# Decays in three banks, the rest of the gelus of z under the scan, two chunks' first products and a third front under the scan, and 4 KB reload runs

## The diff under test

- The decays use three banks instead of two, so a decay may be written two scans ahead and not one.
- Ahead of the scan the gelus of z for chunks 1 to 3 are left out: z is copied out of its banks, and one block of three gelus with its two table loads stands before the decay of step 8. The first broadcasts of B, the first rows of C and the first decays wait for single chunks and not for all four.
- The first products of the shared MLP of chunks 0 and 1 are computed inside the scan, one a step for four steps each, into a bank of their own; ScalarE copies them to a buffer and takes their gelus after the scan.
- The front of chunk 2 (residual, statistics, norm, transposes, routing up to the chosen experts) moves from behind the scan into its last chunk. The sends inside the scan become 13 instead of 11, one a step in runs of five.
- back_sb is laid out by chunk, and the row numbers with it, so that a partition's run in the reload is 4 KB and not 2 KB.

```diff
+EARLY = 2
+Z_STEP = 8
...
-        back = sb("back_sb", [P, TOPK, TILES, D])
-
-
-        u = back[:, 0, :, :].rearrange("p t c -> p (t c)")
+        back = sb("back_sb", [P, NCH, TOPK, CH])
+
+
+        u = back[:, :, 0, :]
         y = u
         z = rows[:, 1, :, 0:D]
-        dt_low = sb("dt_low", [RANK + 1, N])
-        delta = back[:, 1, :, :].rearrange("p t c -> p (t c)")
+        h_pre = sb("h_pre", [P, EARLY, KH, CH])
+        dt_low = h_pre[0:RANK + 1, 0, :, :].rearrange("p k c -> p (k c)")
+        c_rows = h_pre[0:2 * STATES, 1, :, :].rearrange("p k c -> p (k c)")
+        delta = back[:, :, 1, :]
...
-        B_BANK, DECAY_BANK, SUM_BANK = (0, 1), (3, 6), (4, 5)
+        B_BANK, DECAY_BANK, SUM_BANK = (0, 1), (6, 2, 3), (4, 5)
         LATE_ROUTE_BANK = 7
-        EARLY = 2
+        PRE_BANK = 7
...
-                back_rows = back_dram.rearrange("(p k t) c -> p k (t c)", k=TOPK, p=P)
+                back_rows = back_dram.rearrange("(p q r) c -> p q (r c)", q=NCH, p=P)
                 for q in range(NCH):
-                    sp.dma_start(back[:, :, q * TPC:(q + 1) * TPC, :].rearrange("p k t c -> p k (t c)"),
-                                 back_rows[:, :, q * CH:(q + 1) * CH]).then_inc(back_in[q], 16)
-
-            def save_c():
-                for c in range(NCH):
-                    cs = slice(c * CH, (c + 1) * CH)
-                    sp.wait_ge(c_rows_ok, c + 1)
-                    sp.dma_start(c_dram[:, cs], c_rows[STATES:, cs]).then_inc(c_saved, 16)
+                    sp.dma_start(back[:, q, :, :].rearrange("p k c -> p (k c)"), back_rows[:, q, :]).then_inc(back_in[q], 16)
...
             def spread_c(c, n, s):
-                if s == 0:
-                    sp.wait_ge(c_saved, 16 * NCH)
-                    sp.wait_ge(max_ok, NCH)
+                if s == 4:
+                    save_c(3)
+                if n == 0:
+                    sp.wait_ge(c_saved[c], 16)
+                if s < 4:
+                    sp.wait_ge(max_ok, s + 1)
...
-                    if c in (1, 2) and n == 8:
+                    if c and n == 8:
                         inverse_deviation(2, c - 1)
-                    if c == 2 and n >= 10 and n % 2 == 0:
-                        send(1, 0, (n - 10) // 2)
-                    if c == 3 and n in (0, 2, 4, 6, 8):
-                        send(1, 0, 3 + n // 2)
-                    if c == 3 and n in (10, 12, 14):
-                        send(1, 1, (n - 10) // 2)
+                    if c == 2 and n >= 11:
+                        send(1, 0, n - 11)
+                    if c == 3 and n in (0, 2, 4):
+                        send(1, 0, 5 + n // 2)
+                    if c == 3 and n >= 11:
+                        send(1, 1, n - 11)
...
-                send(1, 1, 3)
-                inverse_deviation(2, 2)
-                send(1, 1, 4)
-                send(1, 1, 5)
+                for j in range(5, TOPK * TPC):
+                    send(1, 1, j)
+                send(1, 2, 0)
                 inverse_deviation(2, 3)
-                send(1, 1, 6)
-                send(1, 1, 7)
-                for q in (2, 3):
-                    for j in range(TOPK * TPC):
-                        send(1, q, j)
+                for j in range(1, TOPK * TPC):
+                    send(1, 2, j)
+                for j in range(TOPK * TPC):
+                    send(1, 3, j)
...
+            def shared_pre(q, ks=range(KH)):
+                for k in ks:
+                    act.wait_ge(pre_ok, q * KH + k + 1)
+                    nc.scalar.activation(h_s[:, q % 2, k, :], h_pre[:, q, k, :], ACT.Gelu_apprx_tanh,
+                                         bias=vec[:, k:k + 1]).then_inc(hs_ok, 1)
...
                 copy_z(1)
+                copy_c(2)
                 act.preload_act_table_set("natural_log")
                 for c in range(NCH):
                     act.wait_ge(exp_ok, c + 1)
                     nc.scalar.activation(sp_ln[:, c, :], sp_exp[:, c, :], ACT.Ln, bias=1.0).then_inc(ln_ok, 1)
-                act.preload_act_table_set("gelu_and_others")
-                gelu_copied_z(1)
-                gelu_z(2)
-                gelu_z(3)
+                    if c == 1:
+                        copy_z(2)
                 act.preload_act_table_set("exp_and_others")
-                act.wait_ge(z_conv, NCH)
                 act.wait_ge(a_neg_ok, 1)
...
+                def rest_of_z():
+                    act.preload_act_table_set("gelu_and_others")
+                    for q in range(1, NCH):
+                        gelu_copied_z(q)
+                    act.preload_act_table_set("exp_and_others")
+
+                def copy_pre(q, k):
+                    if q and k == 0:
+                        act.wait_ge(c_saved[NCH - 1], 16)
+                    act.wait_ge(pre_ps, q * KH + k + 1)
+                    nc.scalar.activation(h_pre[:, q, k, :], bank[PRE_BANK][:, :], ACT.Copy).then_inc(pre_ok, 1)
 
                 def late(q, at):
-                    if at == 12:
+                    if at == 13:
                         apply(2, q)
-                    if at == 14:
+                    if at == 15:
                         turn(2, q)
-                    if at == 15:
+                    if at == 16:
                         second_rows(1, q)
-                    if at == 18:
+                    if at == 19:
                         tangent(1, q)
+                    if 19 <= at < 19 + KH:
+                        copy_pre(q, at - 19)
+
+                def last_in_scan(n):
+                    if n == 12:
+                        apply(2, 2)
+                    if n == 14:
+                        turn(2, 2)
 
                 def decays(c, n, s):
-                    if c and n == 3:
+                    if s == Z_STEP:
+                        rest_of_z()
+                    if c and n == 4:
                         copy_y(c - 1)
                     for q in range(EARLY):
                         late(q, s - STATES * (q + 1))
-                    if s >= 2:
-                        act.wait_ge(scanned, s - 1)
+                    if c == NCH - 1:
+                        last_in_scan(n)
+                    if s == 0:
+                        act.wait_ge(max_ok, 3)
+                    elif s == 1:
+                        act.wait_ge(z_conv, 3)
+                    elif s == 2:
+                        copy_z(3)
+                        act.wait_ge(z_conv, 4)
+                        copy_c(3)
                     else:
-                        act.wait_ge(max_ok, NCH)
+                        act.wait_ge(scanned, s - 2)
                     if n == 0:
                         act.wait_ge(delta_pool if c else delta_ok, max(c, 1))
-                    nc.scalar.activation(bank[DECAY_BANK[s % 2]][:, :], delta[:, c * CH:(c + 1) * CH], ACT.Exp,
+                    nc.scalar.activation(bank[DECAY_BANK[s % 3]][:, :], delta[:, c, :], ACT.Exp,
                                          scale=a_neg[:, n:n + 1]).then_inc(decay_ok, 1)
 
                 scan_steps(decays)
                 act.preload_act_table_set("gelu_apprx_tanh_and_others")
-                act.wait_ge(seen_ok, STEPS - 1)
-                shared(1, 0, (0,))
+                tangent(1, 2)
+                act.wait_ge(seen_ok, STEPS - STATES + 2 * KH)
+                shared_pre(0, (0, 1))
+                second_rows(1, 2)
                 copy_y(3)
-                act.wait_ge(seen_ok, STEPS)
-                shared(1, 0, (1,))
-                apply(2, 2)
-                shared(1, 0, (2,))
-                turn(2, 2)
-                shared(1, 0, (3,))
-                second_rows(1, 2)
+                shared_pre(0, (2, 3))
+                shared_pre(1, (0, 1))
                 apply(2, 3)
-                shared(1, 1, (0,))
+                shared_pre(1, (2,))
                 turn(2, 3)
-                tangent(1, 2)
-                shared(1, 1, (1,))
+                shared_pre(1, (3,))
                 second_rows(1, 3)
-                shared(1, 1, (2,))
+                shared(1, 2, (0, 1))
                 tangent(1, 3)
-                shared(1, 1, (3,))
-                shared(1, 2)
+                shared(1, 2, (2, 3))
                 shared(1, 3)
...
+                def last_in_scan(n):
+                    if n == 5:
+                        add_mamba(2)
+                    if n == 6:
+                        spread(2, 2)
+                    if n == 7:
+                        gathered(2, 2)
+                    if n == 9:
+                        scale(2, 2)
+                    if n == 13:
+                        choose(2, (0,))
+                    if n == 14:
+                        choose(2, (1,))
+                    if n == 15:
+                        choose(2, (2, 3))
...
                     if s + 1 < STEPS:
                         drives(s + 1)
                     dve.wait_ge(driven, s + 1)
                     dve.wait_ge(decay_ok, s + 1)
```

(121 more changed lines are left out.)

26 lines of the change are left out of this document (13 added, 13 removed).

## What the kernel has to compute

```python
x = x + 0.5 * ffn(layernorm(x))
x = x + mamba(layernorm(x))
x = x + 0.5 * ffn(layernorm(x))

# ffn(x): a shared MLP 128 -> 512 -> 128 and the top 2 of 8 expert MLPs of the same shape
shared = gelu_tanh(x @ Wfc_s + bfc_s) @ Wproj_s + bproj_s
p, i = top_k(softmax(x @ Wr), 2);  gate = p / sum(p)
routed = sum over e of gate[:, e] * (gelu_tanh(x @ Wfc[e] + bfc[e]) @ Wproj[e] + bproj[e])

# mamba(x), width 128, 16 states
xc, z = split(x @ W_in);  u = gelu(conv4(xc) + b_x);  z = gelu(conv4(z) + b_z)
dt, B, C = split(u @ W_xproj);  delta = softplus(dt @ W_dt + b_dt)
h_t = exp(delta_t * A) * h_{t-1} + delta_t * B_t * u_t      # for each of 128 channels, 16 states
y_t = sum over states of h_t * C_t + u_t * D
out = concat(y, z) @ W_out
```

## The kernel as it stood

| what | value |
|---|---|
| time, median of 3 runs | 467.35 us (467.23 to 468.15) |
| profiled execution, its own time | 469.54 us |
| span of that profile | 467.8 us |
| mean granted TensorE clock | 0.91 |
| busy over the span | PE 372.8, VectorE 295.7, GpSimd 252.8, ScalarE 212.1 us |
| first and last scan instruction start | 201.4 and 326.6 us |
| last send starts, its rows have landed | 361.3 us, 368.5 us |
| PE's last product of the shared MLP ends, first tile of the experts starts | 367.5, 371.2 us |
| back_sb reload, 4 DMAs of 512 KB | landing after a median of 6.2 us |

### Profiler output for the unedited kernel

The page is one execution under the profiler, slowest core; times in us unless marked ns, Lnnn a source line. Parts: engine busy times, 40 slices in busy tenths (PEclk is TensorE's granted clock), DMA queues, the critical chain, the costliest instruction groups (busy, mean ns, idle before and its releaser), DMA issues. The chain is left out here.

```text
span 467.8 us, 8275 instructions
## 1 busy us (share of the span) xinstructions
PE 372.8 (80%) x2191; PEld 262.4 (56%) x2192; DVE 295.7 (63%) x836; ACT 212.1 (45%) x519; POOL 252.8 (54%) x256
## 2 busy tenths in 40 slices
PE   2889849999992198787888867878889799999940
PEld 2737649989992132222232322422466699899940
DVE  6769104434441967689999999999665144444424
ACT  3343216546652267953435325334544056556520
POOL 5578714545543300469866667887757035555540
PEclk9989959999998589959998997997999899999995
DMA  8613624667752300063544443673014626767708
GB/s 237 194 62 116 202 63 109 175 201 204 192 173 67 123 0 8 25 135 138 162 150 115 135 121 110 145 152 115 24 47 113 214 78 180 204 195 189 214 10 268
DMA packets 48257, 62.71 MB, mean 134 GB/s; under 512 B 7282, under 2 KB 24456, under 8 KB 48224
## 3 DMA queue, kind: packets, MB, share of 16 engines
q1 hardware_dynamic: 43536, 53.85, 41.6%
q0 software_dynamic: 4544, 8.47, 5.1%
q10 hardware_dynamic: 144, 0.00, 0.0%
HBM read 51.60 MB, written 11.62 MB: 135 GB/s over the span
## 5 line engine op out<-in xcount | busy, mean ns | idle before, releaser
L645 ACT ACTIVATE place<-bank,place 128x128 f32<-128x128 f32 x312 | 88.9, 368 | 91.0 <-PE bank L1324 91.0
L494 POOL DMA_INDIRECT back<-slot_y,slot_x x78 | 76.5, 980 | 98.5 <-DVE slot_y L1003 79.2
L543 POOL TENSOR_TENSOR place<-place 128x512 f32<-128x512 f32 x64 | 80.8, 1272 | 31.2 <-DVE place L1157 29.2
L1434 PE MATMUL bank<-place,ident 128*128 128x512 f32 x128 | 78.0, 696 | 10.6 <-POOL place L543 10.5
L1324 PE MATMUL bank<-place 128*128 128x128 f32 x624 | 85.7, 283 | 0.0
L1339 PE MATMUL bank<-wproj,place 128*128 x624 | 84.1, 278 | 1.7 <-ACT place L645 0.9
L1157 DVE TENSOR_TENSOR_SCAN place<-bank,place 128x512 f32<-128x512 f32 x64 | 80.4, 1257 | 0.0
L1324 PEld LDWEIGHTS bank<-place 128*128 128x128 f32 x624 | 79.0, 199 | 0.4 <-DVE place L991 0.3
L476 POOL DMA_INDIRECT slots<-rows,slot x64 | 65.8, 1028 | 24.0 <-issue 16.0
L1339 PEld LDWEIGHTS bank<-wproj,place 128*128 128x128 f32 x624 | 76.6, 193 | 3.2 <-issue 2.9
L781 ACT ACTIVATE bank<-back_sb,a_neg 128x512 f32<-128x512 f32 x64 | 44.1, 691 | 69.5 <-DVE place L1157 69.5
(11 more groups left out here) (145 smaller groups left out, 402.4 us busy)
## 6 DMA issues: line engine op xcount, KB each, us to landing
place<-in_L_ffn_Wfc_b_dram SPq DMA_DIRECT2D x78, 258.0 KB, 3.3
place<-c_rows_dram SPq DMA_DIRECT2D x64, 256.0 KB, 3.4
slot_x<-slots SPq DMA_DIRECT2D x78, 65.0 KB, 2.6
back_sb<-back SPq DMA_DIRECT2D x8, 512.0 KB, 6.2
back<-slot_y,slot_x POOLq DMA_INDIRECT x78, 3.4
slots<-pad_rows SPq DMA_DIRECT2D x16, 65.0 KB
xres<-_attn_hidden_states_dram SPq DMA_DIRECT2D x4, 256.0 KB, 3.7
slots<-rows,slot POOLq DMA_INDIRECT x64
```

Of the source, the lines that this page charges most:

```text
L494: pool.indirect_dma_start(out=back_dram[:, :], out_offset=bass.IndirectOffsetOnAxis(ap=slot_x[:, r, ID:ID + 1].bitcast(I32), axis=0), in_= ...
L543: pool.tensor_tensor(seen[:, s % 4, :], state[:, n, :], c_sb[:, s % 4, :], ALU.mult).then_inc(seen_ok, 1)
L645: ins = nc.scalar.activation(slot_h[:, r % NEAR, h, :], bank[FC_BANK[r % NEAR]][:, h * P:(h + 1) * P], ACT.Gelu_apprx_tanh, bias=slot_w[:, ...
L1434: nc.tensor.matmul(bank[SUM_BANK[c % 2]][:, :], ident[:, :], seen[:, s % 4, :], start=False, stop=(n == STATES - 1)).then_inc(summed, 1)
```

## A guess before measuring

VectorE was taken to pace the scan, GpSimd's sends the part behind it. Terms -2.8 + 4 + 0.7 + 2.5 - 5 - 0.6 = -1.2 us gave 466.1 us, range 461.5 to 470.

## On the chip

The kernel now needs 1.5% more time.

The changed kernel took 475.38 us (median of 4 runs, 474.46 to 476.63), the kernel before 467.75 us (467.23 to 470.85): a ratio of 1.0151, 95% interval 1.0100 to 1.0202. It became slower by 5 to 9 us, where 1.2 us of gain had been forecast. The profiled executions are nearer to each other, 474.46 against 469.54 us, with spans of 472.7 and 467.8 us, so the two traces have 4.9 us of it to explain.

A forecast was written before the change was run, and what follows sets the result against it.

The forecast's parts named there:

- VectorE sets the pace, and a third bank speeds no step: Inside the scan: VectorE has almost no idle time, so a third decay bank only lets ScalarE carry the gelus.
- The start, -2.8 us: Ahead of the scan: without three gelus and another load, the first decay starts near 198, the scan 2.8 us earlier.
- The block of three gelus and two table loads inside the scan, +0.7 us: Inside the scan: the gelu block on ScalarE may stall VectorE for 0.7 us.
- The front of chunk 2 inside the scan, +4 us: Inside the scan: the front of chunk 2 brings about 4 us of VectorE work.
- Stalls from early products and runs of sends, +2.5 us: In the scan: eight first products on a busy PE and sends in fives on a busy GpSimd cost 2.5 us.
- The way to the slower side that the prediction named: Loaded scan steps: PE and GpSimd over two steps behind, B broadcasts late, VectorE stalls 6 us, not 2.5; about 470 us.
- The part behind the scan, -5 us: GpSimd's sends are the path; chunk 2's slot wait goes, two sends fewer remain, chunk 3's slots may come last; 5 us gained.
- That the products taken from PE are worth nothing of their own behind the scan: Behind the scan: products PE no longer does there let it keep up, but give no gain of their own.
- The reload, -0.3 us at each of two places: The two reloads, where VectorE idles 7.69 us before the first add, gain about 0.3 us each.

## Looking back

### Why the prediction was wrong

**The main cause.** VectorE sets the pace of the scan and was idle for only 0.5 us of it, and the change put more onto it, and in its way, than the part behind the scan gave back. The scan takes 137.1 us instead of 126.5. The part from its end to the first tile of the experts takes 41.8 us instead of 42.6, since a serial list of reads and transfers on the SP queue, which had 2.6 us to spare, now ends it. With the third front, the early products and the runs of sends all put back, so that only the new start and the reload remain, the kernel takes 465.49 us, a ratio of 0.990 to the kernel before, against 475.38 us and 1.015 for the full change.

**VectorE sets the pace, and a third bank speeds no step: right.** The scans and drives took 79.3 and 40.5 us, where it had been 79.1 and 41.2 with one drive more, and with the start alone the scan was 126.6 us against 126.5.

**The start, -2.8 us: right, a little small.** It was 3.8 us in the profile of the full change and 3.2 us with the start alone; in the eight traces with the new start the first scan lies between 196.0 and 198.9 us, before it was at 201.4. Three gelus and one table load no longer stand ahead of the first decay, and PE's first broadcast of B, which had waited 3.23 us for the last of these gelus, no longer waits for it. How much each of the two gives was not separated.

**The block of three gelus and two table loads inside the scan, +0.7 us: right, a little large.** It costs VectorE one wait for a decay, 0.38 us.

**The front of chunk 2 inside the scan, +4 us: about right.** Its plain work is some 3.3 us of VectorE, an estimate from the durations. Putting the front back behind the scan takes 5.3 us off the scan, as with it go a hold of 1.2 us (the margin, the difference of the two highest logits, took 1.36 us instead of 0.14) and 1.1 us of idle time.

**Stalls from early products and runs of sends, +2.5 us: the size failed, it is 5.6 us.** The way to the slower side that the prediction named, 6 us of stalls and 470 us, was the better size, though it blamed late broadcasts of B, and of these the waits show only 0.2 us. Putting the sends back to every other step gives 3.8 us of scan and brings the ratio to the kernel before from 1.015 to 1.004 (471.54 us); taking the early products out gives 1.8 us of scan, all of it VectorE's wait for the ranks, products on PE that number the rows of each expert. What was missed is how the sends reach VectorE. With a send in each of five steps GpSimd falls behind and does its products with the rows of C in pairs without a gap, and VectorE's small instructions with both inputs in SBUF, or conversions and tensor-scalars from SBUF, are held until GpSimd's product ends: the marks of the chosen experts and their sum took 1.87 and 1.88 us instead of 0.27 and 0.16. These holds, with that of the margin, come to 4.7 us in the profile of the full change, and all of them are gone with the sends put back; 3.8 us of that came back, the rest went to a longer hold at the gates and to waits for PE. The Trainium skill, on its page "SBUF — State Buffer", section "Who interferes with whom", states this as an exclusive lock on the pair of ports that VectorE and GpSimd share, taken by VectorE instructions with two SBUF inputs or in a 2-port mode, while one with at most one SBUF input and outside those modes doesn't contend. The traces agree: the scan (1.27 us) and the drive (0.66 us), each with one input from a bank, run beside products of 1.27 us at their usual length, and no instruction of the other kind lies inside a product in any of the ten traces.

**The part behind the scan, -5 us: this is the step that failed most; it is -0.8 us.** The prediction took GpSimd's sends for the path and saw that the slots of chunk 3 might come last, but it did not look for the next chain behind the sends. The sends did move, and by more than was forecast: the last one starts 31.7 us behind the scan's end (366.36 - 334.69) instead of 34.7 (362.60 - 327.90), and has landed 34.5 us behind it instead of 40.6. But the loads of the experts' rows also stand behind a serial list of the SP queue that begins with the counts of chunk 3, the number of rows for each expert, and lasts 17.6 us: eight reads of an address with a padding transfer each, and eight loads of weights between two reads of the plan. The counts come 21.1 us behind the scan's end, before it was 20.4, since chunk 3's own chain (last product, output, norm, transposes, routing, ranks) wasn't touched. From the first load to the first tile it is 3.1 us, before it was 2.0. So the part takes 21.1 + 17.6 + 3.1 = 41.8 us. In the kernel before it took 20.4 + 17.6 + 2.6 + 2.0 = 42.6, where the 2.6 us are the list's wait for the last send, and no more than that could come back without a shorter or an earlier list. Lengthening the list by two small transfers made the distance from counts to first tile 2.2 us longer in the changed kernel and 0.4 us in the kernel before.

The forecast had no term for the first load of rows, which takes 1.1 us longer until its transpose. It took 1.9 and 2.0 us in the two kernels in which the queue had waited 2.6 us for the sends, and 2.5 to 3.1 us in the other eight. There the loads of weights, of 256 KB each, had been issued 2 us before it and not nearly 5; whether they slow it was not tested.

That the products taken from PE are worth nothing of their own behind the scan was not shown. Put back behind it, they made that part 2.7 us longer, with the counts 3.3 us later; but in the kernel with only the new start the same products stand there in another order of PE's list, and the counts come at 20.4 us. So it is their place in the list that counts. Doing the routing of chunk 3 earlier on PE did not shorten the part (42.8 us): the routing products took 1.88 us instead of 0.96 and the 16 shared products behind them 3.76 instead of 2.03, both at a granted clock of 0.50, where it had been 1.00.

**The reload, -0.3 us at each of two places.** About right. In the two profiles VectorE's idle time before its first add of the reloaded results is 6.99 us instead of 7.69 at the end, and 7.64 instead of 7.62 after the first ffn, but it differs by as much between executions. Over the eight traces with the new layout the means are 7.27 and 7.25 us, over the two with the old one 7.63 and 7.62, so each reload gave nearly 0.4 us. No run tried the layout by itself, and the rest of the 1.1 us from the first tile to the end is not resolved: that stretch takes 95.9 to 97.4 us with the new layout and 97.2 and 97.4 with the old.

With the measured terms the sum is -3.8 + 10.6 - 0.8 - 1.1 = +4.9 us for the two profiles. The medians are 7.6 us apart and the ratio gives 7.1 us; the profiled execution of the kernel before, 469.54 us, was above its median, so 2 to 3 us of the difference are not in these two traces.

### What to carry to other kernels

- Where one engine is saturated, moving work under it is paid in full; before one expects it back behind the stage, the chain that ends that stage must be followed to the second and third candidate, queue lists of small reads and transfers among them. Here the spare time of the next chain, 2.6 us, was the upper bound of the gain, and most of it went to a later start of that chain (0.7 us) and a slower first load (1.1 us).
- When an engine shows no idle time and still got slower, compare the durations of its small instructions with another execution of the same line: a VectorE shown as busy hid holds of 1.2 to 1.7 us each.
- A bundle of changes can hide a good part: the start alone was worth 1.0% (0.5 to 1.5%).

### What the runs showed of the hardware that was not expected

- VectorE instructions of 0.14 to 0.27 us with both inputs in SBUF took 1.36 to 1.88 us when GpSimd's tensor products of 1.25 us ran back to back; two products in a row held one of them through both.
- Inside a GpSimd product, MAX8 and index searches (0.16 us each), the statistics of the norm (0.28 us) and instructions with an input from a bank ran at their usual length.
- On the SP queue a read of an address and its transfer took 1.1 us per piece, and reading eight plan entries 1.7 to 1.9 us; with eight weight loads this made 17.6 us of serial time, to 0.1 us, in the five kernels where nothing else held the queue up.
- The eight routing products took 0.96 us at a granted clock of 1.00, right behind a shared product, and 1.88 us at 0.50, after a wait of 0.69 us in a stretch where PE had been busy for 0.66 of 3.9 us.
- The first load of the experts' rows took 1.9 to 2.0 us to its transpose when the SP queue had paused 2.6 us ahead of it, and 2.5 to 3.1 us when it came right behind the loads of weights.
